# Normalizing the updated targets' rows on VectorE in a graph network's second stage, and a new order of that stage

**Profile.** How to read it: one execution, slowest core, us unless ns; L and a number is a source line. 1 busy time by engine, 2 the same in 40 slices (tenths; PEclk the granted TensorE clock), 3 DMA queues, 4 the chain that set the end, 5 groups by cost and what they waited for, 6 DMA issues and landing times.

```text
span 1550.6 us, 25824 instructions
## 1 busy us (share of the span) xinstructions
PE 1207.5 (78%) x5882; PEld 846.9 (55%) x5882; DVE 1197.1 (77%) x3160; ACT 948.6 (61%) x3701; POOL 946.9 (61%) x713
## 2 busy tenths in 40 slices
PE   2778878776777777776774899999996778887875
PEld 2667767665666566655663466666664334443332
DVE  4887887778777877778774799999996667867764
ACT  2766666688888888888884467667764112222211
POOL 6878778777766655544412644444531788888883
PEclk9876676788887888788887899999998889988987
DMA  5565554355555555555546588788887577767762
GB/s 122 104 98 101 96 101 95 82 149 140 146 142 149 142 143 148 140 144 137 149 115 197 172 275 274 263 264 272 277 269 239 158 230 269 218 215 230 237 228 54
DMA packets 198418, 270.73 MB, mean 175 GB/s; under 512 B 54003, under 2 KB 159467, under 8 KB 191965
## 3 DMA queue, kind: packets, MB, share of 16 engines
q1 hardware_dynamic: 130844, 110.68, 28.0%
q10 hardware_dynamic: 21120, 127.25, 23.5%
q0 software_dynamic: 46400, 32.22, 10.0%
HBM read 191.99 MB, written 77.97 MB: 174 GB/s over the span
## 4 chain that ended last, share of the span: by engine, by line
PE 30%; ACT 21%; issue 13%; POOL 12%; DVE 12%; DMA 9%; SPq 2%; ACTq 1%; DVEq 0%; POOLq 0%
PE bank L1008 9%; PE bank L880 8%; ACT sq_d L676 8%; POOL out L630 6%; POOL gat L639 5%; PE bank L864 5%; PE bank L869 5%; DMA xin<-in_x 4%; ACT ne L685 3%; PE bank L874 2%; DVE zd L1134 2%; ACT sq_e L676 2%; ACT mv_d L669 2%; ACT nd L685 2%; ACT fd L697 2%
## 5 line engine op out<-in xcount | busy, mean ns | idle before, releaser
L1008 PE MATMUL bank<-scaled,wt 128*128 128x500 f32 x800 | 388.8, 606 | 13.5 <-DVE scaled L1332 13.5
L552 POOL DMA_INDIRECT gat<-in_x,gidx x200 | 250.6, 1253 | 188.3 <-DVE x1e L1291 119.2
L864 PE MATMUL bank<-ident,nd 125*128 125x125 f32 x1200 | 223.8, 317 | 142.8 <-DVE nd L1129 123.6
L676 ACT ACTIVATE sq_d<-bank 125x128 bf16<-125x128 f32 x800 | 209.3, 276 | 148.2 <-PE bank L880 137.1
L552 POOL DMA_INDIRECT gat<-tab,sidx x100 | 158.3, 1583 | 205.8 <-PE bank L864 129.0
L1332 DVE TENSOR_TENSOR scaled<-fe,coefb 128x1000 f32<-128x1000 f32 x200 | 237.5, 1195 | 40.2 <-PE bank L1008 22.1
L864 PEld LDWEIGHTS bank<-ident,nd 125*128 125x128 f32 x1200 | 155.3, 161 | 206.7 <-DVE nd L1129 109.7
L676 ACT ACTIVATE sq_e<-bank 125x128 bf16<-125x128 f32 x300 | 77.5, 268 | 233.6 <-PE bank L869 231.3
L1008 PEld LDWEIGHTS bank<-scaled,wt 128*128 128x128 f32 x800 | 142.5, 198 | 122.9 <-issue 87.7
L639 POOL DMA_INDIRECT gat<-tab,sidx x100 | 133.4, 1334 | 77.4 <-DMA tab<-ye 47.2
L697 ACT ACTIVATE fd<-bank,ln 128x500 f32<-128x500 f32 x200 | 151.9, 760 | 35.5 <-PE bank L864 35.0
(11 more groups left out here) (137 smaller groups left out, 2128.8 us busy)
## 6 DMA issues: line engine op xcount, KB each, us to landing
coefb<-coef_dram ACTq DMA_DIRECT2D x50, 2000.0 KB
xin<-in_x ACTq DMA_DIRECT2D x96, 250.0 KB
out<-outr SPq DMA_DIRECT2D x100, 224.0 KB
own_dram<-fo SPq DMA_DIRECT2D x50, 250.0 KB, 2.1
own<-own_dram SPq DMA_DIRECT2D x50, 250.0 KB
tab<-ne SPq DMA_DIRECT2D x50, 224.0 KB
tab<-ye SPq DMA_DIRECT2D x50, 224.0 KB
x_dram<-x1e SPq DMA_DIRECT2D x25, 224.0 KB
```

Of the source, the lines that this page charges most:

```text
L552: pool.indirect_dma_start(out=gat[:, q, j0 + j, :], out_offset=None, in_=tab, in_offset=bass.IndirectOffsetOnAxis(ap=idx[:, i, j:j + 1], a ...
L676: t = nc.scalar.activation(sq[:, j, :], b[0:P, j * D:(j + 1) * D], ACT.Square, accum_out=mv[:, j, SUM:SUM + 1])
L864: t = nc.tensor.transpose(b[:, j * P:(j + 1) * P], rows[:, j, :], ident[0:P, 0:P])
L1008: nc.tensor.matmul(msg_bank[q][:, 0:GE], wt[:, l, 1 + b, :], scaled[:, b % NS, :], start=(b == 0), stop=(b == B1 - 1)).then_inc(m_mm, 1)
```

**Starting point.**

- time, median of 3 runs: 1558.91 us (1552.19 to 1563.58)
- profiled execution: time, span: 1552.38 us, 1550.6 us
- VectorE busy: 1197.1 us (77%)
- ScalarE busy: 948.6 us (61%)
- TensorE busy (matmul): 1207.5 us (78%)
- GpSimd busy: 946.9 us (61%)
- mean granted TensorE clock: 0.86 of full speed

**Computes.**

```python
def _layernorm(x, axis=-1, eps=1e-05):
    m = jnp.mean(x, axis=axis, keepdims=True)
    v = jnp.var(x, axis=axis, keepdims=True)
    return (x - m) / jnp.sqrt(v + eps)
...
    edge_index = jnp.stack([src, dst])
    h = jnp.maximum(_layernorm(x, axis=-1), 0.0)
    x = x + _L0_gnn_ref(h, L0_gnn_Ws, L0_gnn_bs, edge_index, edge_type_5)
    h = jnp.maximum(_layernorm(x, axis=-1), 0.0)
    x = x + _L1_gnn_ref(h, edge_index, edge_type_16, ...)
    return x
```

**Modification.** VectorE forms ne2 with four tensor_scalar instructions, (row - mean) x inverse, in place of four activations on ScalarE with a shift and a scale; the shift is no longer computed for these rows, so the step before is the reciprocal alone. VectorE waits for the reciprocal, the store of the last ne2 and the turning of it. ORDER_A, which all engines follow, has the same steps in another order.

```diff
@@ -354,9 +354,9 @@
             return [(x[0], int(x[1:].rstrip("'")), int(x[-1] == "'")) for x in text.split()]
 
         ORDER_P = steps_in("C0 Z0 Z2 X1 Y0 C3 Z3 X0 Y2 X3 C1 Z1 Y3 C2 Z5 X2 X4 Y5 Y1 Z4 C4 X5 X6 Z6 Y4")
-        ORDER_A = steps_in("G0 E0 Z0 X0 Y0 L0 X1 E1 Z1 Z2 Y1 X2 Y2 Z3 G1 Y3 Z4 X3 E2 Y4 E3 Z5 X4 G2 "
-                           "I0 X5 Z6 Y5 X6 I1 G3 E4 Z0' Z1' L5 Z2' Y0' E5 X0' L6 G4 Z3' E6 X1' Y1' G5 X2' "
-                           "Z4' X3' Y2' G6 Y3' Z5' X4' L7 E7 G7 Y4' E8 X5' Y5' Z6' X6'")
+        ORDER_A = steps_in("L0 Z2 E0 Y2 X0 L5 Z1 G0 X2 Z0 E1 Y1 X1 X4 L6 Y0 E2 X3 Y3 Z3 E3 X5 G1 Y4 Y5 E4 Z5 G3 "
+                           "X6 Z0' E6 G2 Z4 X0' G4 I0 E5 Z6 Z1' Z2' X1' Y2' G6 X2' G5 Y0' X4' L7 Y1' E7 X3' "
+                           "Z3' Z5' Y5' Y3' Z4' Y4' X6' E8 Z6' I1 X5' G7")
         ORDER_B = steps_in("Z0 X0 U0 I0 X1 Z2 N0 M1 Y0 Z1 V0 X2 U1 Z3 M3 U2 M4 Y1 Z4 M5 U4 Y2 Z5 Y4 U3 N1 M6 "
                            "M7 U5 Y3 X4 X3 Z6 Y5 U6 M8 X5 M9 M10 X6 U7")
         ORDER_C = steps_in("I0 U0 M1 V0 U1 M3 U3 M4 U6 U2 M5 N1 N0 M6 U4 U5 M7 M8 U8 U7 M9 O0 N2 M10 U9")
@@ -770,9 +770,6 @@
                         squares(E1, sq_e, mv_y, s_y, n, s_sq, s_sd1)
                     elif (kind, j) == ("G", 3):
                         root_of(mv_t, VAR, 1.0, t_var, n, t_sd)
-                    elif (kind, j) == ("G", 5):
-                        reuse(act, st_nt, MOVED * i)
-                        normalize(ne2, x1e, mv_t, t_rs, n, t_norm)
                     elif (kind, j) == ("G", 7):
                         reuse(act, st_h, 16 * i)
                         bring(fo[:, :], E3[:, 0:GE], t_hT, n, t_h, ACT.Relu)
@@ -1297,7 +1294,15 @@
                         dve.wait_ge(t_x1[q], k + 1)
                         moments(x1e, st_t, mv_t, t_var)
                     elif (kind, j) == ("G", 4):
-                        scale_and_shift(mv_t, t_sd, n, t_rs)
+                        inverse(mv_t, t_sd, n, t_rs)
+                    elif (kind, j) == ("G", 5):
+                        dve.wait_ge(t_rs, n)
+                        reuse(dve, st_nt, MOVED * i)
+                        reuse(dve, t_hT, i)
+                        for t_ in range(TG):
+                            t = v.tensor_scalar(ne2[:, t_, :], x1e[:, t_, :], mv_t[:, t_, MEAN:MEAN + 1],
+                                                mv_t[:, t_, INV:INV + 1], ALU.subtract, ALU.mult)
+                        t.then_inc(t_norm, 1)
                     elif (kind, j) == ("L", 5):
                         reuse(dve, coef_turned, i)
                         v.tensor_copy(coefg[:, :, :], coef[:, bass.ds(i * TG, TG), :]).then_inc(coef_now, 1)
```

**Effect.** Change in run time: -2.6%.

The changed kernel takes 1517.74 us (median of 4 runs, 1511.99 to 1519.27) against 1559.28 us (1552.19 to 1563.58): ratio 0.9737, 95% interval 0.9704 to 0.977, 41.5 us less. The profiled execution after has 1519.27 us. That of before, with 1552.38 us, was the fastest of its runs, so the two traces differ by less than the medians: 33.2 us of span.

The account below looks back on a forecast made before the run. ScalarE was taken to bound the second stage at 18.9 us a group; losing 1.6 us of load, a group was to take likeliest 19.9 us, so 25 x 1.7 = 42 us less: 1517 us, range 1492 to 1550.

Parts of the forecast that it names:

- the sum: Second stage: ScalarE 17.3 us of work a group afterwards, VectorE about 17.4; likeliest group 19.9 us, 42 us less in all.
- ScalarE binds, and VectorE has room: Second stage: ScalarE busy 349.1 of 400 us, VectorE 308.5; VectorE waits 67.3 us for ScalarE's roots.
- ScalarE's 47 us of waits: Second stage before the change: ScalarE's own waits, 2.5 us a group, nearly all for TensorE.
- The order decides whether that arrives: Second stage: the new order puts other ScalarE work between nearly every result and its use, so the 1.6 us can arrive.
- The tensor_scalar, estimated at 0.6 to 0.9 us a group: Four new VectorE instructions a group in the second stage, estimated from statistics over the same 125x128 rows, 0.87 us.
- About half a microsecond: ScalarE's load of next dense rows, behind the second squares, waits for an output addition VectorE reaches only after statistics.
- 25 x 1.7 = 42 us: Second stage's total gain: about 25 groups, from some 21.6 us each to likeliest 19.9 us.
- The way to the other side: Second stage: level engines wait by turns, TensorE at lower clock; 22.7 us a group, 1586 us; slower by over 1%: 0.08.

**Why the time came out as predicted, and which terms did not.**

The forecast was 1517 us, 1492 to 1550; 1517.74 us was measured. So close a hit is partly luck: the sum took 42 us off the second stage, the two traces show 37, and several terms under it were off; that the medians differ by 41.5 us is owed to the spread of the runs as well.

**The main cause.** ScalarE bound the second stage, at 18.9 of 21.74 us a group. Normalizing the targets' rows on VectorE (the offload) takes 1.4 us a group from it, and only together with the new order of the stage's steps does that become time. The offload alone gave 1564.88 us against 1558.57, 0.3% slower; the new order alone 1546.94 us, 0.9% faster; both together are 2.6% faster, where the ratios of the halves multiply to 0.9946 (the percentages are the measured ratios of time, which differ from the quotients of these medians by up to 0.2%). By the traces the offload costs 22.03 - 21.74 = 0.29 us a group in the old order and gains 21.35 - 20.25 = 1.10 us in the new one. With the offload alone ScalarE's work fell to 17.6 us but its waits rose from 2.7 to 4.2, and the group took 22.03 us; with both, its waits were 2.5 and the group 20.25. The wait that the new order spares it is the one for the scale and shift of the second dense rows: 28.0 us in 17 groups with the offload alone, 1.5 us in 18 groups with both.

**ScalarE binds, and VectorE has room: right.** VectorE idled 67.3 of 400 us for ScalarE's roots before and 9.0 of 360 us after. Both engines are now busy 17.5 us a group, near the sum (17.3 and 17.4), though ScalarE's work fell by 1.4 us and not by the 1.6 taken. Of ScalarE's 47 us of waits in 400 us before, which the forecast put down to TensorE nearly whole, 39.8 were for TensorE. The Trainium skill, Perfetto Trace Analysis, section Optimizing Scalar/DVE Operations, says that some operations can run on either of the two engines, and that moving work from a saturated VectorE to ScalarE may make sense. Here work went the other way, off ScalarE, the busier of the two in this stage: 41.5 us less with the new order, 0.3% slower without it.

**"The order decides whether that arrives": right, and stronger than said.** The forecast took 1.6 us from ScalarE and let the order shorten its waits a little. In the old order there was no gain: the tensor_scalar, 1.2 us in a row, stood ahead of the reciprocal and shift of the second dense rows, and ScalarE waited 28.0 us in 17 groups for those. With the tensor_scalar behind that step the wait fell to 10.6 us and the time to 1555.2 us, equal to before within the uncertainty (ratio 0.9956 to 1.0007); ScalarE then waited more for TensorE (30.9 us instead of 21.7 ahead of the squares).

**The tensor_scalar, estimated at 0.6 to 0.9 us a group: too small.** They took 20.2 / 18 = 1.12 us, 347 ns each, where the statistics over the same rows, from which the estimate came, take 279 ns. VectorE's work went up by 0.9 us a group rather than by the 0.7 us of the sum.

**"About half a microsecond" for the load that waits for the output addition: too small, and for another reason than the one given.** ScalarE stood 24.0 / 18 = 1.33 us a group there. The forecast had the addition late because VectorE reaches it only after statistics. In the trace VectorE is through with those in time and then idles 0.89 to 1.00 us ahead of the addition in every group, until TensorE has turned the addition's rows. TensorE was slow there: in one group, just before the addition (604 to 608.5 us), its granted clock was 0.53 of full speed, and eight matmuls took 1.91 us where eight of the same size took 1.04 at a granted clock of 1.00 right after. Without that wait the addition of that group would have ended at 608.45 us (an estimate: VectorE was free at 607.76, and the addition takes 0.69), before the end of ScalarE's root at 608.56, and ScalarE would hardly have waited.

With that load issued three steps later the kernel took 1495.95 us, 21.8 us less than the whole change and 0.95 us a group. That is the worth of the later load with what followed from it, for TensorE's clock in the stage rose too, from 0.83 to 0.88. In the six of 18 groups in which the eight matmuls took 1.05 to 1.16 us, near their time at full clock, the addition waited 0.13 us at most and the group took 19.0 us or less; in the other twelve they took 1.85 to 1.92 us and the group 19.2 to 20.1. ScalarE's waits as a whole only went from 2.7 to 2.5 us a group by the change: those for TensorE shrank (39.8 us in 400 to 12.1 us in 360), and the one for the addition took their place. Without it the group is 19.30 us.

**25 x 1.7 = 42 us: the term was 1.49 us.** The group came to 20.25 us, not 19.9, which is 37 us in 25 groups; the medians differ by 41.5 us. The trace of before is of its fastest run (1552.38 us), and that of after not (1519.27 against a median of 1517.74), so the stage and the medians can't be matched to the microsecond.

**The way to the other side did not come about at its size, but a part of it did.** Two level engines that wait by turns, with TensorE at its lower clock, at 22.7 us a group were the fear; the offload in the old order came nearest, at 22.03 us. The wait for the output addition in the changed kernel is of this kind: ScalarE waits for VectorE, which waits for TensorE at its lower clock.

**What to carry to other kernels.**

When engines follow fixed orders, moving work off the bottleneck leaves a hole there and puts a plug on the other engine: look at what stands right behind the new instructions, who waits for it, and move both together. A half of such a change that measures as nothing (0.3% slower here) says little about the pair. After a new order, look for waits that are not about data: a load issued from a compute engine, which has to wait until its buffer has been read, held up everything behind it, and issuing it three steps later was worth 21.8 us. Follow such a wait back by more than one engine: ScalarE's wait was put down to VectorE, whose own idle time there, 0.89 to 1.00 us, was a wait for TensorE.

**What was not expected of the hardware.**

The four tensor_scalar over 125x128 floats took 1.12 us together, more than the one addition that writes x1e over all 125x512 (0.69 us). The Trainium skill, VectorE: DVE Perf Modes, section "The TRN2 errata — SBUF-src ops pay a fixed extra latency per instruction", says that this latency falls between instructions, so that many small tiles pay it each time and one large tile once; the two durations agree in direction, though they are of different operations. A single tensor_scalar ran from 327 to 562 ns after the change, up to 749 ns in the old order and up to 760 ns in the new one with the load issued later; what made the long ones long was not tried.
